# Three DVE operations per chunk of a gated delta rule are dropped or given to ACT and GpSimd

### Which function is being tuned?

```python
# macaron layer; x is (8, 2048, 1024)
x = x + 0.5 * ffn(layernorm(x))
x = x + attn(layernorm(x))
x = x + 0.5 * ffn(layernorm(x))

# attn: q, k, v = causal depthwise convolutions (4 taps) of x @ W.T, 16 heads of 64
g = log_sigmoid(x @ Wg.T)
beta = sigmoid(x @ Wb.T)
k = k / clip(norm(k), 1e-12)
q = q * Kd ** (-0.5)
def step(S, inp):                      # scan over the 2048 tokens
    q_t, k_t, v_t, g_t, b_t = inp
    Sk = einsum('bhkv,bhk->bhv', S, k_t)
    delta = v_t (x) k_t - Sk (x) k_t
    S = exp(g_t) * S + b_t * delta
    return S, einsum('bhkv,bhk->bhv', S, q_t)
return o.reshape(b, t, 1024) @ Wo.T
```

### Which lines change?

In `_slab_prep` the decay rows `lgrow` are copied out of PSUM by ACT instead of DVE. The fp32 copy `ktm` of the transposed keys is dropped: the squares for the norm are taken from PSUM directly, after the bf16 copy `ktmb` is made, and `khat` is computed from `ktmb`. In `_slab_chain` the decay of the state, `Sm * exp(g)`, goes from DVE to GpSimd.

```diff
-        self.ktm = self._alias("ktm", (128, 512), F32, self.ovl4, 4096)
...
-            ev_lgrow = self.dve(lambda e: e.tensor_copy(self.lgrow[:], ppV[:]),
+            ev_lgrow = self.act(lambda e: e.activation(self.lgrow[:], ppV[:], AF.Copy),
                                 deps=(ev_bc,) + tuple(self.ev_lgrd))
...
-            ev_ktm = self.dve(lambda e: e.tensor_copy(self.ktm[:], ppK[:]),
-                              deps=(ev_kt[-1],) + tuple(self.ev_ktm_rd))
             ev_ktmb = self.dve(
                 lambda e: e.tensor_copy(self.ktmb[:], ppK[:]),
-                deps=(ev_kt[-1], s.now(ET)) if chl == 0 else
-                (ev_kt[-1], self.ev_kc_prev))
-            ev_sq = self.act(lambda e: e.activation(self.ksq[:], self.ktm[:], AF.Square),
-                             deps=(ev_ktm, self.ev_ksq_rd))
+                deps=(ev_kt[-1], s.now(ET)) + tuple(self.ev_ktm_rd) if chl == 0
+                else (ev_kt[-1], self.ev_kc_prev) + tuple(self.ev_ktm_rd))
+            ev_sq = self.act(lambda e: e.activation(self.ksq[:], ppK[:], AF.Square),
+                             deps=(ev_ktmb, self.ev_ksq_rd))
...
             ev_khat = self.dve(lambda e, chl=chl: e.tensor_mul(
                 self.khat[chl][:].rearrange("p (g x) -> p g x", g=8),
-                self.ktm[:].rearrange("p (g x) -> p g x", g=8),
+                self.ktmb[:].rearrange("p (g x) -> p g x", g=8),
                 self.ccv(chl, 7)[:, :, None].broadcast_to((128, 8, 64))),
-                deps=tuple(ev_khs) + (ev_ktm,))
-            self.ev_ktm_rd = (ev_sq, ev_khat)
+                deps=tuple(ev_khs) + (ev_ktmb,))
+            self.ev_ktm_rd = (ev_khat,)
...
-                    deps=(ev_dgr, ev_ktmb, ev_ktm) if h == 0 else (), tp=(r0, r0))
+                    deps=(ev_dgr, ev_ktmb, ev_sq) if h == 0 else (), tp=(r0, r0))
...
-            e_s1 = self.dve(lambda e, cb=cb: e.tensor_mul(
+            e_s1 = self.pool(lambda e, cb=cb: e.tensor_mul(
                 gv(self.Sm), gv(self.Sm), cb(5)),
                 deps=(self.ev_S[0], bd.get("sm")))
```

### Where does the old version spend its time?

One profiled execution on the slowest core, in us unless ns is written; L12 is line 12 of the kernel. 1 busy time (PEld: TensorE's weight loads), 2 busy tenths in 40 slices (PEclk: granted clock), 3 DMA queues, 4 the chain that ended last, 5 costly groups with the idle time before them and its releaser, 6 DMA issues.

```text
span 4042.7 us, 35663 instructions; the slowest of 8 cores (4005.4 to 4042.7 us)
## 1 busy us (share of the span) xinstructions
PE 1250.0 (31%) x12112; PEld 619.7 (15%) x12112; DVE 1398.9 (35%) x2799; ACT 402.1 (10%) x1129; POOL 197.3 (5%) x282
## 2 busy tenths in 40 slices
PE   1553223311233333103343321033333211343254
PEld 0121001111212111102120111031101110221011
DVE  2222214455422244553122445531134554321221
ACT  0225100111000001100000011000000110000021
POOL 2000000000100000001000000100000001000100
PEclk9775555555555555555555555555555555555576
DMA  4002112101611221019213210632222109112102
GB/s 129 0 0 52 34 27 31 22 9 11 19 32 32 47 31 18 8 9 20 41 23 51 26 19 9 25 9 36 37 42 26 15 10 24 22 25 38 42 0 83
DMA packets 284802, 114.94 MB, mean 28 GB/s; under 512 B 203280, under 2 KB 260768, under 8 KB 284608
## 3 DMA queue, kind: packets, MB, share of 16 engines
q0 software_dynamic: 139504, 70.91, 19.9%
q1 hardware_dynamic: 112224, 32.70, 3.4%
q10 hardware_dynamic: 32896, 9.05, 1.1%
HBM read 147.46 MB, written 26.08 MB: 43 GB/s over the span
## 4 chain that ended last, share of the span: by engine, by line
PE 29%; DVE 26%; DMA 23%; issue 12%; ACT 6%; ACTq 2%; DVEq 1%; POOL 1%; SPq 1%; POOLq 0%
PE pp L251 29%; DMA wring<-woT 9%; DMA wring<-wqT 2%; DMA wring<-wkT 2%; DMA wring<-wvT 2%; DVE subtmp L949 2%; DMA scr_tc<-tcst 1%; ACTq L274 1%; DMA lgT<-scr_flat 1%; ACT cacc L660 1%; DVE cacc L956 1%; ACT xTt L459 1%; DVE cacc L663 1%; DVE cacc L666 1%; DVE cacc L669 1%
## 5 line engine op out<-in xcount | busy, mean ns | idle before, releaser
L251 PE MATMUL pp<-x2s,wring 128*128 128x512 bf16 x768 | 339.9, 623 | 572.3 <-DMA wring<-wkT 106.2
L251 PE MATMUL pp<-wring,oT 128*128 128x512 bf16 x256 | 119.4, 621 | 393.8 <-DMA wring<-woT 393.8
L251 PEld LDWEIGHTS pp<-x2s,wring 128*128 128x128 bf16 x768 | 99.6, 139 | 812.0 <-issue 812.0
L651 DVE COPY rawt<-pp 128x512 f32<-128x512 f32 x96 | 66.3, 691 | 398.2 <-PE pp L251 398.2
L1226 DVE TENSOR_TENSOR R<-R,pp 128x512 f32<-128x512 f32 x32 | 20.6, 683 | 481.8 <-PE pp L251 481.8
L660 ACT ACTIVATE cacc<-rawt,cconvb,cconvw 128x512 f32<-128x512 f32 x96 | 78.0, 812 | 1044.9 <-DVE rawt L651 1035.6
L251 PE MATMUL pp<-big,xTt 128*128 128x512 bf16 x512 | 168.2, 488 | 20.0 <-ACT xTt L459 20.0
L251 PE MATMUL pp<-ci,xln 128*128 128x128 bf16 x384 | 79.3, 258 | 305.7 <-ACT xTt L459 249.1
L251 PE MATMUL pp<-stripB,stripA 16*16 16x16 bf16 x2048 | 54.0, 167 | 355.2 <-DMA stripB<-scr_t16t 305.5
L1175 ACT ACTIVATE Sb<-Sm 128x512 bf16<-128x512 f32 x32 | 20.1, 629 | 1356.8 <-DVE Sm L1172 1356.8
L483 DVE SCALAR_TENSOR_TENSOR R<-pp,R 128x512 f32<-128x512 f32 x64 | 44.2, 691 | 293.1 <-PE pp L251 293.1
(11 more groups left out here) (155 smaller groups left out, 2454.6 us busy)
## 6 DMA issues: line engine op xcount, KB each, us to landing
wring<-woT POOLq DMA_DIRECT2D x64, 512.0 KB, 5.2
x2s<-scr_x2t SPq DMA_DIRECT2D x8, 1024.0 KB, 5.9
wring<-wqT POOLq DMA_DIRECT2D x16, 512.0 KB, 5.6
wring<-wkT POOLq DMA_DIRECT2D x16, 512.0 KB, 5.6
wring<-wvT POOLq DMA_DIRECT2D x16, 512.0 KB, 5.6
out<-R SPq DMA_DIRECT2D x16, 512.0 KB, 6.0
R<-x ACTq DMA_DIRECT2D x8, 512.0 KB, 11.3
R<-x POOLq DMA_DIRECT2D x8, 512.0 KB, 9.6
```

What stands on the lines that cost most here:

```text
L251: return e.matmul(out, lhsT, rhs, start=start, stop=stop, tile_position=tp)
L651: e_raw = self.dve(lambda e, pb=pb: e.tensor_copy(self.rawt[:, 3:3 + 512], pb[:, 0:512]), deps=(ev_last,))
```

### How fast was the old version?

| what | value |
|---|---|
| time before, median of 2 runs | 4043.39 us (4039.0 to 4047.78) |
| profiled execution, its own time | 4044.6 us |
| span of its slowest core (all cores 4005.4 to 4042.7) | 4042.7 us |
| DVE busy | 1398.9 us (35%), 2799 instructions |
| PE busy | 1250.0 us (31%) |
| ACT busy | 402.1 us (10%) |
| POOL (GpSimd) busy | 197.3 us (5%) |
| chain that ended last, by engine | PE 29%, DVE 26%, DMA 23%, issue 12%, ACT 6% |

### What was expected?

The prediction took both stages as bound by dependence between DVE, PE and ACT, not by an engine's capacity. 4043 - 27 (state's decay) - 6 (preparation) = 4010 us; it forecast 4011 us, range 3988 to 4044.

### Faster or slower?

Run time went down by 0.66%.

The changed kernel took 4015.85 us (median of 11 runs, 4011.11 to 4028.88) beside 4045.58 us for the kernel before (10 runs): the ratio is 0.9934, 95% interval 0.992 to 0.9947. That is 0.66% faster, about 27 us of the 4045.58 by the ratio; the two medians lie 29.7 us apart. The forecast was 4011 us.

What follows compares the result with a forecast made beforehand.

Steps and rivals of the forecast that it cites:

- The state's decay: In the chain, the multiply moved to GpSimd leaves DVE's path before the state addition: 0.85 us in 32 chunks, 27 us.
- The room for a slower engine: In the chain, a GpSimd multiply has 11.1 us; to be late it must exceed fifteen times DVE's 0.68 us.
- Preparation: In preparation, an earlier bf16 copy lets the squares start near 1593.87 instead of 1594.06: 0.2 us a chunk, 6 us.
- the new wait: In preparation, the squares now wait for the bf16 copy, expected to run from about 1593.1 to 1593.8.
- the rest of the saved DVE time: In preparation, DVE time saved beyond the 6 us was claimed not to be on the path; no size given.
- The rival: In the chain, GpSimd's multiply doubles the next chunk's three DVE operations: 66 us more, 4076 us; no separate chance given.

### Why was the prediction right, and where one step of it failed?

The change made the kernel 0.66% faster (ratio 0.9934, interval 0.992 to 0.9947), 4015.85 us where 4011 was forecast. The forecast was a sum of two terms (4010 us by itself), 27 us for the state's decay and 6 us for preparation, the stage ahead of the chain that works out for each chunk what doesn't need the state. The first is there, the second is not, and that is the miss. The cause of the gain is the decay multiply of the state: it no longer stands on the path between the output and the state addition, and the chunks' work in the chain (from a chunk's first DVE operation to the end of its state addition, 32 chunks) fell from 406.2 to 378.4 us. With this part of the change alone the kernel had a ratio of 0.9937, with the rest of the change alone 1.0005.

**The state's decay: right, in mechanism and size.** The argument was that the multiply needs only the previous chunk's result, so that anywhere earlier it is free, and that its step of 0.85 us vanishes in each of 32 chunks, 27 us. In the traces the time from a chunk's first DVE operation to the start of the state addition fell from 11.98 to 11.12 us, and the sum of the chunks' work by 27.8 us. It is the place and not the engine: with the multiply left on DVE, but issued right behind the chunk's third operation, where DVE waits for TensorE anyway, the chunk's work came to 378.5 us and the ratio to 0.9924 (0.9909 to 0.9939).

**The room for a slower engine: right.** No row had a price for the multiply on GpSimd; the argument used the 11.1 us that it has. It takes 1.06 us (median), 1.6 times DVE's 0.68, and ends at least 11.6 us ahead of the addition.

**Preparation: the step that failed.** The forecast said that with the copy of the decay rows moved to ACT, DVE's bf16 copy of the keys could start at about 1593.1, 0.07 us after the end that the profile gives the key transposes (1593.03), so that the squares come 0.2 us earlier and the stage gets 6 us shorter. That start was wrong: the transposes release their reader later. The reader starts 0.24 us after their modelled end (median) in the kernel before, where DVE's copy of the decay rows had ended just then, and it does so in the changed one too, where DVE had been idle for 2.39 us. So the copy of the decay rows had never held anything up. The bf16 copy moved exactly into the place of the dropped fp32 copy, 3.77 us after the chunk's first operation, and the squares stayed at 4.55 us. The stage went from 728.8 to 729.6 us, and with the preparation part alone the kernel measured 1.0005 (0.9995 to 1.0015): the term of 6 us was worth nothing. The Trainium skill (TensorE: Matmul & The Clock Gate, "The cost: per-tile semaphore tail") says that the semaphore increments of packed matmuls are done one after another, which would delay the release behind a burst of 16. The trace of the kernel before agrees: the longer a dense burst, the later DVE starts behind its modelled end. Behind 16 matmuls 27 ns apart (mean) it is 0.21 to 0.24 us, behind 32 of them 0.32 to 0.39, behind 64 that are 24 ns apart 0.77 (medians over all cores); where the last matmul starts 0.16 us behind the one before it, it is 0.11. No run changed the burst ahead of one and the same reader. A burst of 32 and its reader there, the matmuls' end by these rows at 2089.11, the reader at 2089.49:

```profile
2088.84 0.27 PE L251 MATMUL pp<-Sb,qcs 64*64 64x64 bf16 x2
2089.49 0.69 DVE L1129 TENSOR_TENSOR rbt<-pp,cc 128x512 f32<-128x512 f32 x1 [1.60 <-PE pp L251]
```

**What the dropped copy could have brought.** It was the new wait that took it: the squares had waited for one 0.69 us copy before, and after the change they waited for another. With the squares taken first and the copy made behind their sum, preparation went from 729.6 to 704.0 us and the ratio from 0.9934 to 0.9874. So the fp32 copy lay on the path, as the bf16 copy in its place does; the forecast had reckoned with the new wait, but put the rest of the saved DVE time off the path.

**The rival was real, and missed by a microsecond.** The strongest way to a slower kernel was named as DVE and GpSimd slowing each other. In the changed kernel they don't: in a chunk in which the two come closest the multiply ends at 2027.09 us, and the first DVE operation with both inputs in SBUF starts at 2028.14. DVE's first three operations kept 0.68 to 0.69 us in every chunk of all cores. With three more multiplies ahead of it, so that they overlap, the third operation of the chunk took 1.36 us instead of 0.69, the chunks' work grew by 12.3 us in all and the ratio went to 0.9986 (0.9975 to 0.9997): most of the gain is lost. The forecast's price for the rival, 66 us for three operations of twice the length in all 32 chunks, was too high all the same: the first operation kept its length, the second took 0.08 us more, and only every second chunk was hit, 16 in all, since an output projection or another stage lies ahead of the others. The Trainium skill (SBUF — State Buffer, "Who interferes with whom") says that a DVE instruction with two SBUF inputs contends with a GpSimd instruction that reads SBUF, and that one with at most one such input, outside the modes in which DVE uses both of its ports, does not. The trace agrees on both: the operation that adds two SBUF tiles went from 0.69 to 1.36 us, and the one that reads its product from PSUM kept 0.69 us under the running multiply.

### What carries over to other kernels?

Look for an operation between two links of a recurrence whose inputs are there much earlier, and move it into an idle gap; its own engine will do if it has one in the right place, and a slower engine will do while it is clear of operations that it slows, here DVE's with both inputs in SBUF. When a copy is dropped, check what its reader waits for instead: a gain is there only if the new releaser is earlier than the old. Before you count a copy's removal ahead of a reader of matmul results, take the release from a row where the engine really waited for these matmuls, and not from the matmuls' modelled end.

### What did the runs show of the hardware that I had not expected?

- DVE and GpSimd slow each other when DVE's two inputs both lie in SBUF: 0.69 to 1.36 us on DVE, 1.06 to 1.50 us on GpSimd, in the same overlap. With one big input in PSUM DVE kept 0.69 us.
- One more wait on TensorE seems to have a price; no run changed this wait alone. The matmuls that scale the keys wait for ACT's squares as well as for DVE in the changed kernel, though the squares are done some 7 us earlier. They start 0.257 us after DVE's last operation (median), where it was 0.147. The three other kernels here that have the preparation part show 0.257 as well, and the two with only the decay moved 0.146. That is 0.11 us a chunk, 3.5 us in all; the squares out of PSUM are 0.03 us shorter, and the whole stage grew by 0.8 us in the changed kernel and by 2.4 with the preparation part alone. The rows of it, in the timeline of the kernel before and then of the changed one:

```profile
1600.50 0.68 DVE L817 TENSOR_TENSOR dgr<-ci64d,cc 128x512 bf16<-128x512 bf16 x1
...
1601.33 0.64 PE L251 MATMUL pp<-dgr,ktmb 64*64 64x64 bf16 x16 [8.29 <-DVE dgr L817]
```

```profile
1595.12 0.68 DVE L814 TENSOR_TENSOR dgr<-ci64d,cc 128x512 bf16<-128x512 bf16 x1
...
1596.07 0.64 PE L250 MATMUL pp<-dgr,ktmb 64*64 64x64 bf16 x16 [8.61 <-DVE dgr L814]
```

- A copy or square of 128x512 fp32 out of PSUM took ACT 0.60 us, and DVE 0.69 us for the same copy; the square from SBUF took ACT 0.63 us.
